# A four-layer graph network on eight cores: new order lists, and p·v + x of two more units on VectorE

## The chip, the cores and the metric

The kernel runs on all 8 cores of one Trainium2 chip. The metric is the device time of the slowest core, in microseconds. Each core works on its own eight graphs and sends nothing to the others; what they share is the memory.

## The reference

There are 64 graphs of 128 nodes with 256 features. Four layers follow each other, each with a residual sum and a layer norm over the features:

```
x = layernorm(x + hypergraph_conv(x, adj))      # hidden size 512, relu, layernorm inside, + x
x = layernorm(x + attention(x, adj))            # softmax over the nodes, elu
x = layernorm(x + tanh(gcn(x, adj) @ W + b))
x = layernorm(x + softmax(w) * (x @ Wv))        # w = scale * mask * sum(q * (adj @ k))
```

In the last layer `w` is one number per node, so the softmax gives one factor `p` per node. The last step is x + p·v, with v = x·Wv, then the layer norm, then the store to memory.

## The kernel before

Each core holds its eight graphs as four groups (g = 0 to 3) of two graphs (q = 0, 1), everything in on-chip memory. The work is cut into steps such as `px:2` or `norm1:3`, a name and a group. A step is a small function on one engine: it waits on semaphores, issues one to some twenty instructions and signals. The order in which each engine issues its steps is written out by hand in four lists, `PE_ORDER`, `DVE_ORDER`, `ACT_ORDER` and `POOL_ORDER` (lines 7 to 43), which `run` walks through (L1175). An engine never passes a step whose wait is open: what stands behind it waits too.

The loads are issued by SyncE in one fixed order (L321 to L338): first half of adjacency, x of group 0, the two halves of W1, x of group 1, W2, second half of adjacency, the other x, the small diagonal and node mask (both on `l_diag`), and then the weights of the later layers. Twenty-five `warm` matmuls without use for the result (L369) stand at the head of TensorE's list.

Steps at the head that matter here: `HT_of:g` (L670) turns adjacency into an incidence matrix, with `:2` and `:3` reading the second half. `B_inv:g` (L681, L683) and GpSimd's `HTB_of:g` (L1107) follow it, and `S_product:g` (L423) on TensorE needs them. `gamma_sums` (L618 to L625) needs W2, `W2_mean` (L375) on TensorE needs `gamma_sums`, and `W2_center` (L641) needs `W2_mean`; `S_product:3` waits for `W2_center` also. `loops` (L660) waits for the diagonal and the node mask. `px_low:1` (L730) releases the group 1 product `h_a:1`/`h_b:1` (L358).

In the last layer the last group is split into two units of one graph, so there are five units (i = 0 to 4, `UNITS`, L84). For a unit TensorE makes `u` and `v` (L577, L590, both recorded at L358), VectorE makes `w` (`uz`, L859), TensorE turns it into a row (`wrows`, L597), VectorE takes the maximum (`w_max`, L867 or L870), ScalarE the exponentials (`e_row` L1038, `e_col` L1030) and VectorE the factor p (`p_of`, L876 and L879). Then comes x + p·v:

- units 2, 3, 4: `v3` on VectorE, one instruction per graph (L889), with the statistics of the layer norm behind it (L756, L759)
- units 0, 1 (`V3_APART`): `pv` on ScalarE multiplies by p (L1046), `pv_sum` on GpSimd adds x (L1098), and `v3_stat` on VectorE takes the statistics alone

GpSimd's `scale3` (L1144 to L1151) makes the factors of the norm, and `norm3` applies them, on VectorE (L781) for the graphs named in the last entry of `ON_DVE` and on ScalarE (L1068) for the others. SyncE stores group 0, 1 and 2 with one transfer of 256 KB each, as soon as both graphs of the group are normed, and the graphs of group 3 with one of 128 KB each, strictly in this order (L339 to L345).

Of the kernel before, what the change touches and what calls it, by code (L numbers as in the profile page):

```python
# [5 lines left out]
GROUP = 2  # L6
PE_ORDER = """
    warm:0 warm:1 warm:2 warm:3 warm:4 warm:5 warm:6 warm:7 warm:8 warm:9 warm:10 warm:11 warm:12 warm:13 warm:14
    warm:15 warm:16 warm:17 D_cols:0 D_cols:1 S_product:0 D_rows:0 warm:18 D_rows:1 warm:19 warm:20 px:0 S_product:1
    warm:21 warm:22 h_a:0 px:1 h_b:0 h_a:1 warm:23 W2_mean h_b:1 warm:24 S_product:2 S_product:3 y:0 D_rows:2 ss:0  # L10
    W2_beta px:2 D_rows:3 ss:1 qk_product wa_product h_a:2 py:0 h_b:2 px:3 y:1 x1T:0 h_a:3 wh:0 py:1 wh1_rows:0 h_b:3
    ss:2 y:2 x1T:1 hp:0 wh:1 py:2 wh1_rows:1 y:3 ss:3 nx:0 hp:1 x1T:2 py:3 agg:0 wh:2 x1T:3 wh1_rows:2 wh:3 hp:2
# [15 lines left out]
    small_loads S_of:0 px_high:0 S_of:1 W1_high r_a:0 px_high:1 adjTm_of:0 r_b:0 r_sq:0 r_b:1 r_a:1 W2_high S_of:2  # L28
    S_of:3 r_sq:1 beta_row h_mean2:0 px_high:2 r_a:2 uv_raw UV_high r_b:2 px_high:3 norm0:0 r_sq:2 h_mean2:1 x1_copy:0
    r_a:3 wh_cols:0 score_of:0 adjTm_of:1 r_b:3 e_exp:0 norm0:1 wh_scaled:0 h_mean2:2 x1_copy:1 h_exp:0 adjTm_of:2  # L30
    r_sq:3 wh_cols:1 ATd_of:0 score_of:1 e_exp:1 norm1:0 h_mean2:3 wh_scaled:1 norm0:2 adjTm_of:3 nx_copy:0 x1_copy:2
    ATd_of:1 h_exp:1 norm0:3 tanh:0 wh_cols:2 x1_copy:3 score_of:2 e_exp:2 wh_scaled:2 norm1:1 wh_cols:3 h_exp:2
# [6 lines left out]
    identity HTB_of:2 HTB_of:3 sq_sum:0 sq_sum:1 xb_of:0 h_rstd:0 W2_low r_low_b:1 xb_of:1 scale0:0 xb_of:2 r_low_b:2  # L39
    h_rstd:1 sq_sum:2 xb_of:3 AT_of:0 scale0:1 r_low_b:3 h_rstd:2 deg_rsqrt sq_sum:3 scale1:0 scale0:2 h_rstd:3 UV_low  # L40
    scale0:3 scale1:1 AT_of:1 scale2:0 scale1:2 scale1:3 scale2:1 scale2:2 scale2:3 pv_sum:0 scale3:0 pv_sum:1
    scale3:1 scale3:2 scale3:3 scale3:4
# [1184 lines left out]
```

## Time and profile before

| | us |
|---|---|
| median of 3 runs (103.89 to 104.3) | 103.93 |
| profiled execution | 104.95 |
| its span on the slowest core (core 3) | 103.1 |
| its spans on the eight cores | 100.8 to 103.1 |

The span goes from the first to the last instruction of a core, so 1.85 us of the profiled execution's time lie around it. Engines are PE (TensorE matmul), PEld (its weight loads), DVE (VectorE), ACT (ScalarE), POOL (GpSimd), SP (SyncE); an engine's letter q (SPq) marks its queue issuing DMAs.

### The profile page before, as it was taken

What the parts mean: (1) busy time and instruction counts of PE and PEld (TensorE: products, weight loads), DVE (VectorE), ACT (ScalarE), POOL (GpSimd) and SP (SyncE); (2) the same over time, 40 slices, a digit from 0 to 9 for tenths busy, and PEclk for the clock granted to TensorE, in tenths of its full rate; (3) what the DMA queues carried; (4) which work ended last, traced back from release to release, by engine and by line L of the source; (5) the groups of instructions that cost most, each with busy time, mean ns of one, the idle gap of its engine ahead of it and who ended that gap; (6) DMA issues with size and microseconds to landing.
All of it is one profiled execution on the core that took longest, in us unless ns stands there. A gap on an engine that the chain in (4) does not pass through costs nothing.

```text
span 103.1 us, 1986 instructions; the slowest of 8 cores (100.8 to 103.1 us)
## 1 busy us (share of the span) xinstructions
PE 91.6 (89%) x614; PEld 84.6 (82%) x614; DVE 76.2 (74%) x277; ACT 62.4 (61%) x164; POOL 53.4 (52%) x100
## 2 busy tenths in 40 slices
PE   5999999979999999999999999899999999996000
PEld 5999999968999999899899886578998899995000
DVE  1039169698598996592796698798999998899910
ACT  1301560599302975387948939899938696887500
POOL 2000000453999996995899953714081427744720
PEclk9999999999999999999999999999999999999955
DMA  0968999882000000000000000000000000020273
GB/s 10 124 70 236 270 311 183 178 254 96 14 0 0 6 0 0 3 0 6 3 0 0 0 0 0 3 0 0 6 0 0 0 0 3 0 94 14 105 136 68
DMA packets 5291, 5.65 MB, mean 55 GB/s; under 512 B 1184, under 2 KB 4256, under 8 KB 5280
## 3 DMA queue, kind: packets, MB, share of 16 engines
q1 hardware_dynamic: 4848, 5.52, 22.5%
q8 instruction: 5, 0.08, 0.3%
q10 hardware_dynamic: 432, 0.01, 0.2%
q14 instruction: 6, 0.05, 0.1%
HBM read 4.47 MB, written 1.05 MB: 54 GB/s over the span
## 4 chain that ended last, share of the span: by engine, by line
PE 61%; DVE 11%; DMA 9%; SPq 8%; ACT 3%; issue 2%; POOLq 1%; POOL 0%; DVEq 0%; ACTq 0%
PE ps L358 13%; PE ps L364 12%; DMA nmask<-in_nodemask_t 9%; PE ps L498 9%; SPq L325 4%; PE ps L567 4%; PE ps L518 3%; PE ps L512 3%; PE ps L495 3%; PE ps L552 3%; PE ps L545 3%; DVE bn L756 2%; PE ps L398 2%; PE ps L449 2%; DVE VY L889 2%
## 5 line engine op out<-in xcount | busy, mean ns | idle before, releaser
L1144 POOL TENSOR_TENSOR vare<-mv,eps 128x2 f32<-128x2 f32 (+1 forms) x17 | 3.9, 228 | 19.3 <-DVE mv L759 19.3
L756 DVE BATCH_NORM_STATS2 bn<-VY 128x6 f32<-128x256 f32 x32 | 12.0, 415 | 0.3 <-POOL VY L1098 0.2
L1148 POOL TENSOR_TENSOR rstd<-vare,neg_half 128x2 f32<-128x2 f32 (+1 forms) x17 | 11.8, 695 | 0.1
L969 ACT ACTIVATE r<-ps,b_sb 128x256 f32<-128x256 f32 x16 | 6.5, 467 | 6.5 <-PE ps L358 5.6
L1107 POOL TENSOR_TENSOR HTB<-HTx,Binv 128x256 f32<-128x256 f32 x2 | 1.2, 614 | 17.8 <-DVE Binv L681 17.8
L358 PE MATMUL ps<-wuv_hi,FT_hi 128*128 128x256 f32 x32 | 10.0, 314 | 0.0
L1051 ACT ACTIVATE X<-VY,nmr,rstd 128x256 f32<-128x256 f32 x12 | 7.2, 598 | 4.6 <-POOL nmr L1151 4.5
L369 PE MATMUL ps<-ones 128*128 128x128 f32 x50 | 8.8, 337 | 1.1 <-DVE ones L608 1.1
L369 PEld LDWEIGHTS ps<-ones 128*128 128x128 f32 x50 | 8.2, 251 | 1.1 <-DVE ones L608 1.1
L358 PE MATMUL ps<-wuv_lo,FT_hi 128*128 128x256 f32 x32 | 8.9, 279 | 0.0
L358 PE MATMUL ps<-wuv_hi,FT_lo 128*128 128x256 f32 x32 | 8.9, 279 | 0.0
L364 PE MATMUL ps<-raw_gat,FTP 128*128 128x258 f32 x32 | 7.8, 386 | 0.2 <-ACT FTP L941 0.2
L364 PE MATMUL ps<-raw_gcn,FTP 128*128 128x256 f32 x32 | 7.7, 382 | 0.0
L358 PE MATMUL ps<-FT_hi,w_hi 128*128 128x256 f32 x24 | 7.5, 314 | 0.0
L498 PE MATMUL ps<-w_hi,r_hi 128*128 128x258 f32 x24 | 7.0, 294 | 0.0
L1130 POOL TENSOR_TENSOR VY<-VY 128x512 f32<-128x512 f32 x4 | 5.3, 1331 | 3.3 <-ACT VY L984 3.3
L364 PEld LDWEIGHTS ps<-raw_gat,FTP 128*128 128x128 f32 x32 | 5.8, 189 | 1.4 <-ACT FTP L941 0.7
L498 PE MATMUL ps<-w_lo,r_hi 128*128 128x258 f32 x24 | 6.8, 283 | 0.0
L498 PE MATMUL ps<-w_hi,r_lo 128*128 128x258 f32 x24 | 6.8, 283 | 0.0
L358 PE MATMUL ps<-FT_lo,w_hi 128*128 128x256 f32 x24 | 6.8, 282 | 0.0
L358 PE MATMUL ps<-FT_hi,w_lo 128*128 128x256 f32 x24 | 6.7, 280 | 0.0
L364 PEld LDWEIGHTS ps<-raw_gcn,FTP 128*128 128x128 f32 x32 | 5.8, 190 | 0.9 <-ACT FTP L945 0.3
(156 smaller groups left out, 297.9 us busy)
## 6 DMA issues: line engine op xcount, KB each, us to landing
out_x<-X SPq DMA_DIRECT2D x3, 256.0 KB, 3.9
adjT<-in_adj_t SPq DMA_DIRECT2D x2, 256.0 KB, 6.5
X<-in_x SPq DMA_DIRECT2D x2, 256.0 KB, 9.5
raw_w<-in_w_t SPq DMA_DIRECT2D x2, 256.0 KB, 10.0
raw_w<-in_w_t SPq DMA_DIRECT2D x1, 512.0 KB, 7.7
X<-in_x SPq DMA_DIRECT2D x1, 512.0 KB, 8.8
raw_qk_t<-in_wqk_t SPq DMA_DIRECT2D x1, 512.0 KB, 12.5
raw_gat_t<-in_gat_w_t SPq DMA_DIRECT2D x1, 256.0 KB, 11.3
```

The source lines that it names most:

```text
L325: sp.dma_start(flat_x[:, G:2 * G, :], x[:, G:2 * G, :]).then_inc(l_x[1], 16)
L358: last = mm(dst, left(s, k), right(w, k), start=k == 0 and n == 0, stop=k == KD - 1 and n == len(PARTS) - 1)
L364: last = mm(dst, left(k), right(k), start=k == 0, stop=k == KD - 1)
L369: mm(ps[:, SPARE, 0:N], ones[:], ones[:], start=True, stop=True)
L498: last = mm(dst, R[s][:, g, k, q, :], W2[w][:, k, :], start=k == 0 and n == 0, stop=k == KH - 1 and n == len(PARTS) - 1)
L567: mm(rows_of(g, 0)[:, q, :], adjTm[:, g, q, :], X[:, g, q, :], start=True, stop=True).then_inc(s_zps, 1)
L756: T.bn_stats(bn6[:, layer, g, q, :], V[:, g, q, :]).then_inc(s_bn[layer], 1)
L969: last = A(r[:, g, m, :, :].rearrange("p q n -> p (q n)"), ps[:, 2 * g + 1 - m // 2, m % 2 * G * N:(m % 2 + 1) * G * N], ACT.Relu, bias=b1 ...
L1051: A(X[:, g, q, :], V[:, g, q, :], ACT.Identity, scale=rstd[:, layer, g, q:q + 1], bias=nmr[:, layer, g, q:q + 1]).then_inc(s_xna[layer], 1)
L1130: P.tensor_tensor(sq[:, g, 0:2, :, :], sq[:, g, 0:2, :, :], sq[:, g, 2:4, :, :], ALU.add).then_inc(s_sqhalf, 1)
L1144: P.tensor_tensor(vare[:, layer, g, cols], mv[:, layer, g, cols, 1], eps[:, cols], ALU.add).then_inc(s_vare[layer], 1)
L1148: P.tensor_tensor(rstd[:, layer, g, cols], vare[:, layer, g, cols], neg_half[:, cols], ALU.pow).then_inc(s_rstd[layer], 1)
```

## The change

Three things change. All four order lists are written anew. `V3_APART` is gone, with `pv`, `pv_sum` and `v3_stat`: units 0 and 1 take the same `v3` on VectorE as the others. And in layer 4 the norm of graph 0 of groups 0 and 1 goes from ScalarE to VectorE; its steps `norm3:0` and `norm3:1` stand near the end of VectorE's list, behind `v3:4`. The set of TensorE steps is the same.

```diff
 PE_ORDER = """
...
-    warm:15 warm:16 warm:17 D_cols:0 D_cols:1 S_product:0 D_rows:0 warm:18 D_rows:1 warm:19 warm:20 px:0 S_product:1
-    warm:21 warm:22 h_a:0 px:1 h_b:0 h_a:1 warm:23 W2_mean h_b:1 warm:24 S_product:2 S_product:3 y:0 D_rows:2 ss:0
+    warm:15 warm:16 warm:17 warm:18 D_cols:0 warm:19 S_product:0 warm:20 D_rows:0 D_cols:1 warm:21 warm:22 px:0
+    warm:23 S_product:1 D_rows:1 warm:24 h_b:0 px:1 h_a:0 W2_mean h_b:1 h_a:1 S_product:2 S_product:3 y:0 D_rows:2
...
-    wh1_rows:3 nx:1 z:0 x3T:0 agg:1 hp:3 nx:2 u:0 agg:2 v:0 nx:3 wrows:0 x3T:1 agg:3 z:1 u:1 x3T:2 v:1 wrows:1 z:2
-    x3T:3 u:2 z:3 u:3 wrows:2 u:4 wrows:3 v:2 wrows:4 v:3 v:4
+    wh1_rows:3 nx:1 z:0 x3T:0 agg:1 hp:3 nx:2 u:0 agg:2 v:0 nx:3 wrows:0 x3T:1 agg:3 z:1 u:1 x3T:2 v:1 z:2 wrows:1
+    x3T:3 u:2 z:3 u:3 wrows:2 v:2 wrows:3 u:4 v:3 wrows:4 v:4
 DVE_ORDER = """
-    const w_cols HT_of:0 B_inv:0 HT_of:1 HTB_early:0 B_inv:1 D_early:0 D_early:1 HTB_early:1 PT_of:0 PT_of:1 W1_low
-    HT_of:2 px_low:1 gamma_sums B_inv:2 loops HT_of:3 B_inv:3 W2_center beta_sums D_inv mask_of:0 PT_of:2 b2_halved
...
+    const HT_of:0 w_cols HT_of:1 B_inv:0 HTB_early:0 B_inv:1 D_early:0 HTB_early:1 PT_of:0 mask_of:0 D_early:1 PT_of:1
+    W1_low gamma_sums px_low:1 HT_of:2 B_inv:2 HT_of:3 B_inv:3 W2_center beta_sums r_high_b:1 D_inv r_high_a:1
...
-    p_of:0 v2:3 v2_stat:3 uz:1 norm2:3 w_max:1 x3_low:2 v3_stat:0 p_of:1 x3_low:3 uz:2 uz:3 w_max:2 v3_stat:1 uz:4
-    p_of:2 w_max:3 v3:2 p_of:3 w_max:4 v3:3 p_of:4 v3:4 norm3:2 norm3:4
+    v2:3 v2_stat:3 uz:1 x3_low:2 p_of:0 norm2:3 v3:0 w_max:1 x3_low:3 uz:2 p_of:1 uz:3 w_max:2 v3:1 p_of:2 w_max:3
+    uz:4 v3:2 p_of:3 w_max:4 v3:3 p_of:4 v3:4 norm3:0 norm3:1 norm3:2 norm3:4
 ACT_ORDER = """
...
-    ATd_of:3 norm1:3 tanh:2 norm2:1 nx_copy:3 x3_high:1 e_row:0 e_col:0 tanh:3 norm2:2 z_of:1 pv:0 x3_high:2 norm2:3
-    e_row:1 e_col:1 x3_high:3 z_of:2 pv:1 z_of:3 norm3:0 e_row:2 e_col:2 e_col:3 e_row:3 norm3:1 e_col:4 e_row:4
+    nx_copy:2 norm1:3 tanh:2 norm2:1 nx_copy:3 x3_high:1 e_col:0 tanh:3 norm2:2 z_of:1 x3_high:2 e_row:0 norm2:3
+    adjTm_of:3 x3_high:3 z_of:2 e_col:1 e_row:1 z_of:3 norm3:0 e_col:2 e_row:2 e_row:3 e_col:3 norm3:1 e_row:4 e_col:4
     norm3:2 norm3:3
...
-    ON_DVE = (((0,),)*4, ((0,),)*4, ((0,),)*4, ((),(),(0,),(1,)))
+    ON_DVE = (((0,),) * 4, ((0,),) * 4, ((0,),) * 4, ((0,), (0,), (0,), (1,)))
-    V3_APART = (0, 1)
...
-                    pe.wait_ge(s_pv if 0 in V3_APART else s_v3, G)
+                    pe.wait_ge(s_v3, G)
...
-            def v3_stat(i):
-                statistics(3, i, s_pvx, V3_APART.index(i))
...
             def v3(i):
...
                     T.scalar_tensor_tensor(V[:, g, q, :], v_of(g, q), pcol[:, g, q:q + 1], X[:, g, q, :],
                                            ALU.mult, ALU.add).then_inc(s_v3, 1)
-                statistics(3, g, s_v3, g - len(V3_APART), graphs)
+                statistics(3, g, s_v3, graphs=graphs)
...
-            def pv(i):
-                g, graphs = UNITS[i]
-                act.wait_ge(s_pcol, i + 1)
-                for q in graphs:
-                    act.wait_ge(s_v, each(g, q))
-                    A(V[:, g, q, :], v_of(g, q), ACT.Copy, scale=pcol[:, g, q:q + 1]).then_inc(s_pv, 1)
...
-            def pv_sum(i):
-                g, graphs = UNITS[i]
-                pool.wait_ge(s_pv, each(V3_APART.index(i), graphs[-1]))
-                P.tensor_tensor(V[:, g, :, :], V[:, g, :, :], X[:, g, :, :], ALU.add).then_inc(s_pvx, G)
```

## Rows read from the trace of the kernel before

**Rows 1.** Spans and mean granted clock, of three of the eight cores.
```profile
core 2: 102.2 us, clock 0.967
core 3: 103.1 us, clock 0.974
core 5: 100.9 us, clock 0.976
```

**Rows 2.** Waits of core 3, TensorE: engine, line, releaser, us in total, times, longest.
```profile
PE ps L423 <- DVE raw_w2c L641: 0.6, 1, 0.6
PE ps L545 <- ACT VY L1011: 0.5, 1, 0.5
PE ps L567 <- DVE X L764: 0.2, 1, 0.2
PE ps L364 <- ACT FTP L941: 0.2, 1, 0.2
```

**Rows 3.** Timeline of core 3, head: start, us, engine, line, op, idle before.
```profile
19.03 0.17 DVE L660 TENSOR_SCALAR no_loop<-diag 128x8 f32<-128x8 f32 x1 [0.79 <-DMA nmask<-in_nodemask_t]
...
19.78 1.65 DVE L641 SCALAR_TENSOR_TENSOR raw_w2c<-raw_w,gamma_sb,ps 128x256 f32<-128x256 f32 x4
...
21.58 0.69 PE L423 MATMUL ps<-HTx,HTB 128*128 128x130 f32 x4 [0.64 <-DVE raw_w2c L641]
```

**Rows 4.** Timeline of core 2, TensorE, `D_cols:0`, its first useful step.
```profile
7.88 0.95 PE L407 MATMUL ps<-w_one,HTx 128*128 128x2 f32 x8
```

**Rows 5.** Timeline of core 3, VectorE, from `v3_stat:0` on.
```profile
87.11 0.76 DVE L756 BATCH_NORM_STATS2 bn<-VY 128x6 f32<-128x256 f32 x2 [0.20 <-POOL VY L1098]
...
90.38 0.48 DVE L859 CUSTOM_DVE_ANT_0 VY<-ps,VY,smask 128x256 f32<-128x256 f32 x1 [0.65 <-PE ps L358]
...
92.94 0.86 DVE L889 SCALAR_TENSOR_TENSOR VY<-ps,pcol,X 128x256 f32<-128x256 f32 x2
...
93.72 0.74 DVE L756 BATCH_NORM_STATS2 bn<-VY 128x6 f32<-128x256 f32 x2
```

**Rows 6.** Timeline of core 3, VectorE, its last three instructions.
```profile
97.45 0.18 DVE L759 BATCH_NORM_AGGREGATE mv<-bn 128x2 f32<-128x6 f32 x1
97.55 0.38 DVE L781 TENSOR_SCALAR X<-VY,mv,rstd 128x256 f32<-128x256 f32 x1
98.65 0.41 DVE L781 TENSOR_SCALAR X<-VY,mv,rstd 128x256 f32<-128x256 f32 x1 [0.71 <-POOL rstd L1148]
```

**Rows 7.** Timeline of core 3, ScalarE and GpSimd in the last layer.
```profile
87.05 0.47 ACT L1030 ACTIVATE ecol<-wcol,nwmax 128x1 f32<-128x1 f32 x2
...
88.38 0.85 ACT L1046 ACTIVATE VY<-ps,pcol 128x256 f32<-128x256 f32 x2
...
89.43 1.29 POOL L1098 TENSOR_TENSOR VY<-VY,X 128x512 f32<-128x512 f32 x1
89.54 0.60 ACT L1024 ACTIVATE VY<-ps 128x512 f32<-128x512 f32 x1 [0.32 <-PE ps L567]
```

**Rows 8.** Timeline of core 3, SyncE's queue: the fifth load and the last three stores.
```profile
2.61 3.87 SPq L325 DMA_DIRECT2D X<-in_x  x1
...
97.96 0.33 SPq L342 DMA_DIRECT2D out_x<-X  x1
98.34 1.07 SPq L345 DMA_DIRECT2D out_x<-X  x2
```

**Rows 9.** Half microseconds of core 3: busy (count) by engine, clock, DMA share, GB/s.
```profile
98.50:99.00 0.50, 0.00 (x0) 0.00 (x0) 0.35 (x1) 0.00 (x0) 0.11 (x1) 0.50 0.41 164
...
99.50:100.00 0.50, 0.00 (x0) 0.00 (x0) 0.00 (x0) 0.00 (x0) 0.00 (x0) 0.50 1.20 100
...
101.50:102.00 0.50, 0.00 (x0) 0.00 (x0) 0.00 (x0) 0.00 (x0) 0.00 (x0) 0.50 0.21 31
```

**Rows 10.** The same of core 5.
```profile
97.00:97.50 0.50, 0.00 (x0) 0.00 (x0) 0.30 (x1) 0.00 (x0) 0.00 (x0) 0.50 0.93 365
...
98.50:99.00 0.50, 0.00 (x0) 0.00 (x0) 0.00 (x0) 0.00 (x0) 0.00 (x0) 0.50 0.21 43
```

More of the change, by code:

```diff
@@ L8 @@
     warm:0 warm:1 warm:2 warm:3 warm:4 warm:5 warm:6 warm:7 warm:8 warm:9 warm:10 warm:11 warm:12 warm:13 warm:14
-    warm:15 warm:16 warm:17 D_cols:0 D_cols:1 S_product:0 D_rows:0 warm:18 D_rows:1 warm:19 warm:20 px:0 S_product:1
-    warm:21 warm:22 h_a:0 px:1 h_b:0 h_a:1 warm:23 W2_mean h_b:1 warm:24 S_product:2 S_product:3 y:0 D_rows:2 ss:0
-    W2_beta px:2 D_rows:3 ss:1 qk_product wa_product h_a:2 py:0 h_b:2 px:3 y:1 x1T:0 h_a:3 wh:0 py:1 wh1_rows:0 h_b:3
-    ss:2 y:2 x1T:1 hp:0 wh:1 py:2 wh1_rows:1 y:3 ss:3 nx:0 hp:1 x1T:2 py:3 agg:0 wh:2 x1T:3 wh1_rows:2 wh:3 hp:2
@@ L13 @@
-    wh1_rows:3 nx:1 z:0 x3T:0 agg:1 hp:3 nx:2 u:0 agg:2 v:0 nx:3 wrows:0 x3T:1 agg:3 z:1 u:1 x3T:2 v:1 wrows:1 z:2
-    x3T:3 u:2 z:3 u:3 wrows:2 u:4 wrows:3 v:2 wrows:4 v:3 v:4
+    warm:15 warm:16 warm:17 warm:18 D_cols:0 warm:19 S_product:0 warm:20 D_rows:0 D_cols:1 warm:21 warm:22 px:0
+    warm:23 S_product:1 D_rows:1 warm:24 h_b:0 px:1 h_a:0 W2_mean h_b:1 h_a:1 S_product:2 S_product:3 y:0 D_rows:2
+    ss:0 W2_beta px:2 qk_product h_b:2 D_rows:3 h_a:2 ss:1 px:3 wa_product py:0 y:1 h_a:3 x1T:0 h_b:3 py:1 wh:0 ss:2
@@ L15 @@
+    wh1_rows:0 y:2 x1T:1 hp:0 ss:3 wh:1 py:2 wh1_rows:1 y:3 nx:0 x1T:2 hp:1 py:3 agg:0 wh:2 x1T:3 wh1_rows:2 wh:3 hp:2
+    wh1_rows:3 nx:1 z:0 x3T:0 agg:1 hp:3 nx:2 u:0 agg:2 v:0 nx:3 wrows:0 x3T:1 agg:3 z:1 u:1 x3T:2 v:1 z:2 wrows:1
+    x3T:3 u:2 z:3 u:3 wrows:2 v:2 wrows:3 u:4 v:3 wrows:4 v:4
 """
 DVE_ORDER = """
-    const w_cols HT_of:0 B_inv:0 HT_of:1 HTB_early:0 B_inv:1 D_early:0 D_early:1 HTB_early:1 PT_of:0 PT_of:1 W1_low
-    HT_of:2 px_low:1 gamma_sums B_inv:2 loops HT_of:3 B_inv:3 W2_center beta_sums D_inv mask_of:0 PT_of:2 b2_halved
@@ L19 @@
-    PT_of:3 h_var:0 smask_cols r_high_a:1 r_high_b:1 r_low_a:1 px_low:2 y_of:0 mask_of:1 v0:0 degrees r_high_a:2
-    r_high_b:2 px_low:3 wa_cols norm0:0 r_low_a:2 h_var:1 y_of:1 v0:1 r_high_a:3 e_mask:0 r_low_a:3 norm0:1 r_high_b:3
-    e_rec:0 h_var:2 y_of:2 v1_pos:0 v1:0 v0:2 e_mask:1 norm1:0 e_rec:1 h_var:3 norm0:2 y_of:3 v0:3 v1_pos:1 agg_b:0
+    const HT_of:0 w_cols HT_of:1 B_inv:0 HTB_early:0 B_inv:1 D_early:0 HTB_early:1 PT_of:0 mask_of:0 D_early:1 PT_of:1
+    W1_low gamma_sums px_low:1 HT_of:2 B_inv:2 HT_of:3 B_inv:3 W2_center beta_sums r_high_b:1 D_inv r_high_a:1
@@ L22 @@
+    b2_halved PT_of:2 mask_of:1 h_var:0 px_low:2 PT_of:3 r_low_a:1 y_of:0 v0:0 wa_cols px_low:3 loops r_high_b:2
+    degrees norm0:0 h_var:1 y_of:1 r_high_a:2 v0:1 r_low_a:2 r_high_b:3 r_high_a:3 e_mask:0 norm0:1 e_rec:0 r_low_a:3
+    h_var:2 v1_pos:0 y_of:2 v1:0 v0:2 e_mask:1 smask_cols norm1:0 norm0:2 e_rec:1 h_var:3 y_of:3 v0:3 agg_b:0 v1_pos:1
     norm0:3 v1:1 e_mask:2 v2:0 e_rec:2 v2_stat:0 norm1:1 v1_pos:2 norm2:0 e_mask:3 v1:2 e_rec:3 x3_low:0 norm1:2
-    agg_b:1 v1_pos:3 v1:3 v2:1 v2_stat:1 agg_b:2 norm1:3 uz:0 norm2:1 v2:2 v2_stat:2 w_max:0 x3_low:1 agg_b:3 norm2:2
@@ L24 @@
-    p_of:0 v2:3 v2_stat:3 uz:1 norm2:3 w_max:1 x3_low:2 v3_stat:0 p_of:1 x3_low:3 uz:2 uz:3 w_max:2 v3_stat:1 uz:4
-    p_of:2 w_max:3 v3:2 p_of:3 w_max:4 v3:3 p_of:4 v3:4 norm3:2 norm3:4
+    agg_b:1 v1_pos:3 v1:3 v2:1 v2_stat:1 norm1:3 agg_b:2 uz:0 norm2:1 v2:2 v2_stat:2 x3_low:1 w_max:0 agg_b:3 norm2:2
+    v2:3 v2_stat:3 uz:1 x3_low:2 p_of:0 norm2:3 v3:0 w_max:1 x3_low:3 uz:2 p_of:1 uz:3 w_max:2 v3:1 p_of:2 w_max:3
+    uz:4 v3:2 p_of:3 w_max:4 v3:3 p_of:4 v3:4 norm3:0 norm3:1 norm3:2 norm3:4
@@ L26 @@
 """
 ACT_ORDER = """
[L28 to L32, printed above, removed]
@@ L33 @@
-    score_of:3 norm2:0 nx_copy:1 ATd_of:2 e_exp:3 x3_high:0 wh_scaled:3 norm1:2 h_exp:3 z_of:0 tanh:1 nx_copy:2
-    ATd_of:3 norm1:3 tanh:2 norm2:1 nx_copy:3 x3_high:1 e_row:0 e_col:0 tanh:3 norm2:2 z_of:1 pv:0 x3_high:2 norm2:3
-    e_row:1 e_col:1 x3_high:3 z_of:2 pv:1 z_of:3 norm3:0 e_row:2 e_col:2 e_col:3 e_row:3 norm3:1 e_col:4 e_row:4
+    small_loads S_of:0 px_high:0 S_of:1 W1_high px_high:1 r_b:0 r_a:0 r_sq:0 r_a:1 S_of:2 S_of:3 r_b:1 r_sq:1
+    h_mean2:0 W2_high px_high:2 adjTm_of:0 uv_raw beta_row r_b:2 UV_high px_high:3 r_a:2 r_sq:2 h_mean2:1 norm0:0
@@ new lines @@
+    x1_copy:0 r_a:3 r_b:3 r_sq:3 wh_cols:0 score_of:0 e_exp:0 norm0:1 adjTm_of:1 wh_scaled:0 h_mean2:2 x1_copy:1
+    h_exp:0 ATd_of:0 wh_cols:1 adjTm_of:2 score_of:1 ATd_of:1 norm1:0 e_exp:1 h_mean2:3 norm0:2 wh_scaled:1 nx_copy:0
+    ATd_of:2 ATd_of:3 h_exp:1 x1_copy:2 norm0:3 tanh:0 wh_cols:2 x1_copy:3 score_of:2 e_exp:2 wh_scaled:2 norm1:1
+    wh_cols:3 h_exp:2 score_of:3 norm2:0 nx_copy:1 e_exp:3 z_of:0 x3_high:0 wh_scaled:3 norm1:2 h_exp:3 tanh:1
+    nx_copy:2 norm1:3 tanh:2 norm2:1 nx_copy:3 x3_high:1 e_col:0 tanh:3 norm2:2 z_of:1 x3_high:2 e_row:0 norm2:3
@@ L38 @@
 POOL_ORDER = """
[L39 to L42, printed above, removed]
+    identity HTB_of:2 HTB_of:3 sq_sum:0 sq_sum:1 xb_of:0 xb_of:1 h_rstd:0 W2_low xb_of:2 r_low_b:1 AT_of:0 xb_of:3
+    scale0:0 h_rstd:1 sq_sum:2 AT_of:1 r_low_b:2 scale0:1 sq_sum:3 h_rstd:2 deg_rsqrt r_low_b:3 scale1:0 scale0:2
+    h_rstd:3 UV_low scale0:3 scale1:1 scale2:0 scale1:2 scale1:3 scale2:1 scale2:2 scale2:3 scale3:0 scale3:1 scale3:2
+    scale3:3 scale3:4
 """
@@ L247, in gnn_stack_kernel @@
         s_uvhi, s_uvlo, s_smask, s_loops = sem("s_uvhi"), sem("s_uvlo"), sem("s_smask"), sem("s_loops")
-        s_pv, s_pvx = (sem("s_pv"), sem("s_pvx")) if V3_APART else (None, None)
         s_HT, s_Binv, s_wBe, s_HTB, s_AT = sem("s_HT"), sem("s_Binv"), sem("s_wBe"), sem("s_HTB"), sem("s_AT")
@@ L257, in gnn_stack_kernel @@
         s_fthi = [sem(f"s_fthi{i}") for i in range(LAYERS)]
-        s_ftlo = {i: sem(f"s_ftlo{i}") for i in (0, 3)}
+        s_ftlo = [sem(f"s_ftlo{i}") for i in range(LAYERS)]
         s_bn = [sem(f"s_bn{i}") for i in range(LAYERS)]
@@ L890, in v3 @@
                                            ALU.mult, ALU.add).then_inc(s_v3, 1)
-                statistics(3, g, s_v3, g - len(V3_APART), graphs)
+                statistics(3, g, s_v3, graphs=graphs)
             run((const, gamma_sums, beta_sums, W2_center, b2_halved, wa_cols, smask_cols, loops, W1_low, HT_of, B_inv, D_inv, degrees,
                  PT_of, mask_of, px_low, x3_low, r_high_a, r_high_b, r_low_a, norm0, norm1, norm2, norm3, h_var, y_of,
-                 v0, e_mask, e_rec, v1_pos, v1, agg_b, v2, v2_stat, uz, w_max, p_of, v3, w_cols, HTB_early, D_early,
-                 v3_stat), DVE_ORDER)
+                 v0, e_mask, e_rec, v1_pos, v1, agg_b, v2, v2_stat, uz, w_max, p_of, v3, w_cols, HTB_early, D_early), DVE_ORDER)
         @block.scalar
@@ L1072, in _ @@
                  ATd_of, adjTm_of, r_a, r_b, r_sq, h_mean2, wh_cols, score_of, e_exp, wh_scaled, h_exp, tanh, z_of,
-                 e_col, e_row, pv, norm0, norm1, norm2, norm3), ACT_ORDER)
+                 e_col, e_row, norm0, norm1, norm2, norm3), ACT_ORDER)
         @block.gpsimd
@@ L1169, in v2 @@
                                 ).then_inc(s_v2p, G)
-            run((identity, pv_sum, W2_low, r_low_b, UV_low, HTB_of, AT_of, deg_rsqrt, xb_of, sq_sum, h_rstd, scale0, scale1,
+            run((identity, W2_low, r_low_b, UV_low, HTB_of, AT_of, deg_rsqrt, xb_of, sq_sum, h_rstd, scale0, scale1,
                  scale2, scale3, v2), POOL_ORDER)
```

## The prediction

> **What bounds the kernel now.** I read the spans of the cores first, then who TensorE waits for, then the timelines of the head and of the last 15 us, and last the DMA share by half microseconds.
>
> The slowest core is core 3 with 103.1 us, core 2 follows with 102.2 [rows 1]. TensorE's list is a solid block: from its first matmul on, its waits are 0.6, 0.5, 0.2 and 0.2 us, 1.5 us in all [rows 2]. So until its last products it sets the pace. On core 2, which has no wait in the head, the first useful step starts only at 7.88 [rows 4], behind the warm-up matmuls: there nothing can be gained by better waits.
>
> That pace ends at `uz:3`. VectorE idles 0.65 us for TensorE and starts `uz:3` at 90.38 [rows 5]; from there to the end of the last statistics (97.45 + 0.18 = 97.63) it has no wait that is marked [rows 6]. This is a chain of VectorE alone. Then GpSimd makes the last factors, VectorE's last norm runs 98.65 to 99.06 [rows 6], the last store is issued at 99.08 (98.34 + 1.07 less one issue of 0.33) [rows 8], and the span ends 4.0 us later. So the end is "TensorE until `uz:3`, VectorE until 97.63, norm, stores", and each part is reckoned by itself.
>
> **Head.** The new lists take two waits of core 3 away. `loops` held VectorE 0.79 us for the node mask, and behind it stood `HT_of:3` and `W2_center`, for which TensorE stood idle 0.64 us before `S_product:3` [rows 3]. Now `loops` is far behind. `gamma_sums` goes ahead of `px_low:1`, which lies some 0.7 us later for it (15.63 before), but TensorE has three more warm-ups in front of `h_b:0` and W2_mean, the first user, comes at about 17.1, when the sums are done (about 16.3). Without the wait `W2_center` ends near 19.9, and `S_product:3` is due at about 20.5. So 0.64 us are gained, plus some 0.2 us since `D_cols:1` no longer waits for `HT_of:1` directly behind `D_cols:0`. I take 0.85 us on core 3, from bounds 0 (the wait comes back at `W2_mean`) and 1.5 (all of [rows 2]). The slowest core gains at most 0.9, as core 2 takes its place at 102.2. The number of warm-ups is 25 on both sides, so their moves cost nothing in sum.
>
> **Middle.** The other waits of TensorE, 0.9 us before `wh:3`, `hp:2` and `z:0` [rows 2], hang on chains over ScalarE and VectorE whose order is the same in the new lists; I take 0, with bounds 0 and -0.9. The moves of `y:1`, `wh:0`, `py:1` shift TensorE's steps by one product and leave the suppliers at least 0.4 us each; 0 too, up to +0.5 if one of them comes late.
>
> **`v3:0`.** Before, `v3_stat:0` was two statistics pairs on VectorE. Now two passes of p·v + x are ahead of them. From the start of such a pair to the start of its statistics it is 93.72 - 92.94 = 0.78 us [rows 5]. It falls before `uz:3`, where VectorE has 0.65 and 0.20 us of idle time [rows 5]. The cover just holds 0.78. But `w_max:1` now stands behind `v3:0` and is done near 88.4 instead of 86.2. ScalarE then makes `e_col:1` (0.47) [rows 7] and `e_row:1` and comes to `z_of:3` at 89.9; before, it did so at 89.54 [rows 7]. `uz:3` needs `z_of:3`: 0.12 us later. If the cover fails, +0.3 more.
>
> **`v3:1`.** It stands behind `uz:3`, where VectorE is the chain: its two passes cost the full 0.78 us. `p_of:2`, `w_max:3` and `uz:4` only change places. Another 0.07 for `p_of:4`, which finds its `e_row:4` just in time. Sum up to the last statistics: 0.12 + 0.78 + 0.07 = +0.97 us. ScalarE loses the two `pv` (0.85 each) and GpSimd the two sums (1.29) [rows 7], all of it off this chain, so nothing comes back. Bounds +0.65 (if uz:3 comes earlier by the freed ScalarE) and +1.4.
>
> A word on that. While `pv_sum:1` ran (89.43 to 90.72) [rows 7], `uz:3` started at 90.38 and took its usual 0.48 [rows 5]. [...]
>
> **Norms.** `norm3:0`, `norm3:1`, `norm3:2` now stand behind `v3:4`. GpSimd needs from 97.63 to 98.65, 1.02 us, for the last factors, and one norm already lay in this gap, beginning 0.08 before it [rows 6]. Three norms at a pitch of 0.32 to 0.38 fill it to the brim: +0.0 to +0.1. I take 0.
>
> **Stores.** This is what the change does not hide. SyncE stores in the order of the groups, and group 0 now waits for `norm3:0`, so all five stores, 1.05 MB, start after VectorE's last statistics; before, two of the three 256 KB stores were long gone and 0.52 MB was left. Now:
> - New time of the last statistics: 97.63 - 0.85 + 0.97 = 97.75. First norm done 0.30 later (97.93 - 97.63), store issued at about 98.1. On core 3 the third store was issued at 97.96 [rows 8] and bytes move from about 98.7 [rows 9]: 0.8 us. So bytes from 98.9.
> - Duration of the bytes, lower bound: core 5 moved its 0.52 MB from 97.0 to 98.6 [rows 10], 1.6 us; twice that is 3.2. From the last byte to the end of the span it is 100.9 - 98.6 = 2.3. End: 98.9 + 3.2 + 2.3 = 104.4.
> - Upper bound: core 3 needed 98.7 to 101.6 for the same bytes, with 100 GB/s in its slow stretch [rows 9], 2.9 us, and 1.5 to the end. End: 98.9 + 5.8 + 1.5 = 106.2.
> - Five of eight cores look like core 5, three like core 3. Now all cores write twice as much at once. I take 105.2, some 0.8 above the lower end.
>
> The Trainium skill's HBM Reference, section "Specifications (TRN2)", gives each of two streaming cores of a pair about 358 GB/s. By that 1.05 MB takes 2.9 us, an estimate from that page, and the span would end near 104.1. Core 3's stretch at 100 GB/s [rows 9] is far below this share, so I stay above.
>
> Issuing can be the limit too. A store costs SyncE 0.33 and the next starts 0.38 later [rows 8]: the fifth goes out at 98.1 + 4 x 0.38 = 99.6 at the earliest. With the 4.0 us from last issue to end as now, that gives 103.6, a floor. In the head the fifth load in a row sat 3.87 us in the queue [rows 8]. Were it so here, the end would be 98.1 + 1.5 + 3.9 + 4.0 = 107.5; but three of these five stores have only half of the load's rows per transfer, so I give it little.
>
> **Sum.** Against the profiled execution: span 103.1 to 105.2, +2.1 us, which is -0.85 (head), +0.97 (VectorE), +2.0 (stores). Its time goes from 104.95 to 107.05. The median of the runs is 1.02 below the profiled execution, so 103.93 + 2.1 = 106.0. If the timed runs don't have the wait for the node mask, there is no 0.85 to gain: up to 106.9.
>
> **Rivals.**
> 1. The bytes of the stores hide behind their issue. Then the end is the floor, 103.6, +0.5 to +0.7: 104.5. For it: core 5's rate. Against it: 1.05 MB does not fit between 98.9 and 99.6 + 0.8 on any core.
> 2. The stores crowd the memory on all cores as on core 3, or the queue blocks: span 106.2 or more, time about 107.1. For it: the 100 GB/s. Against it: five cores don't show it, with half the bytes.
> 3. Not slower. TensorE's head decides: if the new lists remove all 1.5 us of waits [rows 2] and the 0.2 at `D_cols:1`, `uz:3` starts 1.7 earlier, the last statistics are 0.7 earlier than before (-1.7 + 0.97), and the five issues give 0.5 back (floor of rival 1): 103.93 - 0.2 = 103.7. It decides from 1.5 us of removed waits on the slowest core and bytes that hide. Against it: core 2 has no head wait to lose, and the middle chain is unchanged.
> 4. The change does not do what it says: if VectorE's added passes were covered (TensorE late by other reasons), +2.0 - 0.85 is left, 105.1, inside the first case's range.
>
> **How the numbers follow.** A difference under 0.5% (0.52 us) can't be told from none. The forecast, with rival 4 in it, 58%, 106.0 (own range 105.1 to 106.9); rival 1 15%, 104.5; rival 2 20%, 107.1; rival 3 7%, 103.7. The line of "slower" is 104.45: the forecast, rival 2 and a good half of rival 1 lie above it, 0.87; 0.09 within 0.5%; 0.04 faster. Range 104.4 to 107.5: it leaves out rival 3 and the blocked queue.
>
> **What would show it.** In the new profile: no wait of TensorE before L423 (head); `uz:3` with its 0.65 us of idle time nearly gone; a pair of L889 between `uz:3` and `uz:4`, and about 7.6 to 8.3 us from `uz:3` to the last statistics where it was 7.25; four L781 at the end, the first three inside GpSimd's gap; no store before the last statistics, all five issued within 1.6 us, DMA share near 1 for 3 us and more, and 5.5 us or more from the last statistics +0.3 to the end. It is wrong if the stores land within 4 us of the last issue, or if `uz:3` starts more than 1 us earlier on the slowest core.

## The result and the profile after

The changed kernel takes 107.02 us, median of 4 runs (106.62 to 107.25), against 104.12 us (103.89 to 104.44) for the kernel before on the same chip: a ratio of 1.0266 [1.0206, 1.0326]. It is 2.7% slower, 2.9 us between the medians. Ratios go by undisturbed runs alone: in some executions the cores of one die run slower, and those are left out. The same kernel run once more (below) gave 1.0264 [1.0209, 1.0319]. The profiled execution took 107.22 us with a span of 105.4, 1.8 around it as before; the span rose by 2.3 us.

The span and clock of three cores after, as in [rows 1]:

```profile
core 0: 105.3 us, clock 0.956
...
core 2: 105.4 us, clock 0.962
...
core 5: 102.1 us, clock 0.972
```

Six of the eight cores now lie above the slowest of before (103.1), and even core 5, the fastest, is 1.2 us longer than it was (100.9). The cost is on every core, not on one. The line of busy times of the slowest core, core 2:

```profile
PE 91.4 (87%) x614; PEld 83.7 (79%) x614; DVE 77.4 (73%) x283; ACT 60.6 (57%) x158; POOL 51.8 (49%) x98
```

TensorE does the same work and less of the span is its own: what grew lies behind it. That is to be read in VectorE's timeline. The columns are start, busy time, engine, line, operation, tiles, and the idle time before it. Here core 2 after, to be held against [rows 5] and [rows 6]:

```profile
86.02 0.87 DVE L883 SCALAR_TENSOR_TENSOR VY<-ps,pcol,X 128x256 f32<-128x256 f32 x2
...
89.97 0.48 DVE L856 CUSTOM_DVE_ANT_0 VY<-ps,VY,smask 128x256 f32<-128x256 f32 x1 [0.22 <-PE ps L355]
...
90.71 0.87 DVE L883 SCALAR_TENSOR_TENSOR VY<-ps,pcol,X 128x256 f32<-128x256 f32 x2
91.50 0.74 DVE L753 BATCH_NORM_STATS2 bn<-VY 128x6 f32<-128x256 f32 x2
...
96.73 0.17 DVE L876 TENSOR_TENSOR pcol<-ecol,prec 128x1 f32<-128x1 f32 x1 [0.20 <-DVE prec L873]
...
97.92 0.18 DVE L756 BATCH_NORM_AGGREGATE mv<-bn 128x2 f32<-128x6 f32 x1
98.01 1.56 DVE L778 TENSOR_SCALAR X<-VY,mv,rstd 128x256 f32<-128x256 f32 x4
```

Three things are to be seen. The first new pair of passes (86.02) lies in front of `uz:3`, and the idle time there fell from 0.65 to 0.22. The second (90.71) lies behind it, and from the start of `uz:3` to the end of the last statistics it is now 98.10 - 89.97 = 8.13 us, where it was 7.25; the value is 8.12 to 8.18 on all eight cores. And the last line holds four norms instead of two in GpSimd's gap; they end 1.47 us behind the statistics, where it was 1.43.

SyncE's queue on the same core, against [rows 8]:

```profile
98.42 1.34 SPq L339 DMA_DIRECT2D out_x<-X  x3
99.81 0.94 SPq L342 DMA_DIRECT2D out_x<-X  x2
```

All five stores leave behind the last statistics, one each 0.46 us. From the start of the last issue (99.81 + 0.94 less one issue of 0.45, so 100.30) to the end of the span it is 5.1 us, where it was 4.0. The bytes show in the half microseconds of core 2 (window, its length, then PE, PEld, DVE, ACT, POOL, the clock's columns, and last DMA share and GB/s), against [rows 9] and [rows 10]:

```profile
99.00:99.50 0.50, 0.00 (x0) 0.00 (x0) 0.38 (x2) 0.00 (x0) 0.13 (x1) 0.50 0.40 160
99.50:100.00 0.50, 0.00 (x0) 0.00 (x0) 0.08 (x1) 0.00 (x0) 0.00 (x0) 0.50 1.14 397
100.00:100.50 0.50, 0.00 (x0) 0.00 (x0) 0.00 (x0) 0.00 (x0) 0.00 (x0) 0.50 1.26 123
100.50:101.00 0.50, 0.00 (x0) 0.00 (x0) 0.00 (x0) 0.00 (x0) 0.00 (x0) 0.50 1.16 131
...
102.00:102.50 0.50, 0.00 (x0) 0.00 (x0) 0.00 (x0) 0.00 (x0) 0.00 (x0) 0.50 1.21 311
102.50:103.00 0.50, 0.00 (x0) 0.00 (x0) 0.00 (x0) 0.00 (x0) 0.00 (x0) 0.50 0.84 156
...
103.50:104.00 0.50, 0.00 (x0) 0.00 (x0) 0.00 (x0) 0.00 (x0) 0.00 (x0) 0.50 0.39 102
```

The DMA engines are full from 99.5 to about 103, with a stretch at 123 to 131 GB/s in the middle, like core 3's slow stretch of [rows 9]. From the last statistics to the end it is 105.4 - 98.1 = 7.3 us on this core, and 6.86 in the mean of the eight (5.74 to 7.89), where it was 5.14 (4.81 to 5.57).

The head, TensorE of core 2 after, against [rows 2] and [rows 3]. First the waits (total, times, longest), then three rows of the timeline:

```profile
PE ps L542 <- ACT VY L1004: 0.5, 1, 0.5
PE ps L372 <- DVE g_w L622: 0.4, 1, 0.4
PE ps L594 <- DVE wcol L856: 0.4, 1, 0.4
PE ps L361 <- ACT FTP L934: 0.2, 1, 0.2
PE ps L446 <- DMA X<-in_x: 0.2, 1, 0.2
PE ps L564 <- DVE X L761: 0.2, 1, 0.2
```

```profile
7.39 0.51 PE L404 MATMUL ps<-w_one,HTx 128*128 128x2 f32 x4
...
17.28 0.70 PE L372 MATMUL ps<-g_w,mean_all 128*128 128x256 f32 x2 [0.45 <-DVE g_w L622]
...
20.82 1.06 PE L420 MATMUL ps<-HTx,HTB 128*128 128x130 f32 x8
```

The wait before `S_product:3` is gone (no bracket in the last row), and a wait of 0.45 for the gamma sums stands at `W2_mean` instead. On core 0 another new one came, since `qk_product` now comes earlier than its weights:

```profile
PE ps L395 <- DMA raw_qk_t<-in_wqk_t: 1.4, 1, 1.4
```

The three old waits of the middle are there as before: 0.5, 0.2, 0.2. A wait of 0.4 to 0.5 for VectorE's `uz:4`, before `wrows:4` (L594), is new on all eight cores. It ends at 93.36 on core 2, behind `uz:3`, where TensorE no longer sets the pace.

### The profile page after: what moved, and what is told of

Same layout as the page of the kernel before. It is cut to its first block, busy times and chain, and to the rows that moved or that the text cites. A ratio compares the mean times of both kernels' runs of the same rounds, so it can differ in the third digit from the quotient of the medians.

```text
span 105.4 us, 1982 instructions; the slowest of 8 cores (102.1 to 105.4 us)
## 1 busy us (share of the span) xinstructions
PE 91.4 (87%) x614; PEld 83.7 (79%) x614; DVE 77.4 (73%) x283; ACT 60.6 (57%) x158; POOL 51.8 (49%) x98
## 4 chain that ended last, share of the span: by engine, by line
PE 63%; DMA 12%; DVE 11%; ACT 3%; issue 2%; SPq 2%; POOLq 1%; POOL 0%; DVEq 0%; ACTq 0%
PE ps L355 16%; PE ps L361 12%; DMA raw_w<-in_w_t 12%; PE ps L495 8%; PE ps L564 4%; PE ps L515 3%; PE ps L509 3%; PE ps L492 3%; PE ps L542 3%; PE ps L549 3%; DVE VY L883 2%; DVE bn L753 2%; PE ps L446 2%; PE ps L395 2%; PE ps L503 1%
```

## The experiments

Two theories had to be told apart. **T**: the loss is the late stores, because their group waits for a norm that now stands behind everything, and about a third of it is the pass added to VectorE's last chain; the head gives nothing back in the median. **Rivals**: the VectorE passes carry most of the loss; or the stores are limited by the number of their issues rather than by when their bytes may start; or the head gains and something else eats the gain. In the table "chain" is from the start of `uz:3` to the end of the last statistics, "rest" is from there to the end of the span, mean of eight cores of the profiled execution. Each ratio is against runs of the kernel before made beside that kernel (104.1 to 104.6 in the median), so it is not the quotient by the first row's time.

| kernel | time, us | ratio to before, 95% | chain | rest |
|---|---|---|---|---|
| before | 104.12 | 1 | 7.25 | 5.14 |
| after | 107.02 | 1.0266 [1.0206, 1.0326] | 8.13 | 6.86 |
| after, once more | 106.75 | 1.0264 [1.0209, 1.0319] | 8.13 | 7.17 |
| after, norms of g0, g1 back on ScalarE | 104.47 | 1.0006 [0.9968, 1.0043] | 8.13 | 4.94 |
| before, norms moved only | 106.29 | 1.0196 [1.0089, 1.0303] | 7.25 | 6.40 |
| before, v3 passes only | 106.57 | 1.0192 [1.0052, 1.0332] | 8.22 | 4.84 |
| new lists up to the last layer, old end | 103.91 | 0.9977 [0.9933, 1.0020] | 7.26 | 5.08 |
| after, norms earlier | 104.85 | 1.0061 [1.0024, 1.0098] | 8.60 | 5.05 |
| after, groups 0, 1 not stored | 105.34 | 1.0118 [1.0082, 1.0155] | 8.13 | 5.86 |
| after, groups 0 to 2 in one transfer | 106.02 | 1.0183 [1.0132, 1.0234] | 8.13 | 6.56 |
| after, groups 0 to 2 in thirds | 107.39 | 1.0302 [1.0233, 1.0371] | 8.13 | 7.51 |
| new lists, old end, group 2's norm on ScalarE | 103.16 | 0.9915 [0.9885, 0.9946] | 7.26 | 4.28 |
| the last and the v3 passes | 104.10 | 0.9991 [0.9960, 1.0022] | 8.21 | 4.09 |
| the last but one and eps on VectorE | 103.07 | 0.9906 [0.9872, 0.9940] | 7.26 | 4.35 |

**The norms, from both sides.** One takes them out of the changed kernel, the other puts them alone into the kernel before.

```diff
 # after, norms back
-    ON_DVE = (((0,),) * 4, ((0,),) * 4, ((0,),) * 4, ((0,), (0,), (0,), (1,)))
+    ON_DVE = (((0,),) * 4, ((0,),) * 4, ((0,),) * 4, ((), (), (0,), (1,)))
 # before, norms only
-    p_of:2 w_max:3 v3:2 p_of:3 w_max:4 v3:3 p_of:4 v3:4 norm3:2 norm3:4
+    p_of:2 w_max:3 v3:2 p_of:3 w_max:4 v3:3 p_of:4 v3:4 norm3:0 norm3:1 norm3:2 norm3:4
-    ON_DVE = (((0,),)*4, ((0,),)*4, ((0,),)*4, ((),(),(0,),(1,)))
+    ON_DVE = (((0,),)*4, ((0,),)*4, ((0,),)*4, ((0,),(0,),(0,),(1,)))
```

> The changed kernel with one part undone: in layer 4 the norm of graph 0 of groups 0 and 1 goes back to ScalarE, so the stores of groups 0 and 1 can start early. Theory A (the bunched stores cost some 2 us, VectorE's two extra passes some 1 us): 2 us faster than the changed kernel, ratio to the kernel before 1.005 to 1.012 (+0.5 to +1.3 us); last statistics about 8.1 to 8.5 us after uz:3 (ScalarE has one more norm in front of e_col:2), two L342-like issues left behind the last statistics, bytes of only 0.52 MB there. Rival B (the time is lost in the order lists in front, the stores hide): no more than 0.5 us off the changed kernel, ratio 1.02 or more.

> The kernel before with one part of the change alone: the norms of graph 0 of groups 0 and 1 on VectorE behind v3:4, lists otherwise as before. Theory A: VectorE's chain keeps its 7.25 us from uz:3 to the last statistics, all five stores come after it, +1.7 to +2.5 us, ratio 1.016 to 1.024. Rival B (the queue issues them in time and only the issues count): +0.5 us, ratio 1.005.

With the norms back the loss is gone: 1.0006 [0.9968, 1.0043], 2.6% under the changed kernel though every VectorE pass is still there. That is more than was expected (1.005 to 1.012): the longer chain, 8.13, should have left part of the loss; it is taken up again below. The norms alone bring 1.0196 [1.0089, 1.0303], as expected, with a wide interval. The timeline of core 2 in the kernel before with the norms moved has the same two signs, four norms and the stores behind them, at an unchanged chain of 97.73 + 0.18 - 90.67 = 7.24:

```profile
90.67 0.48 DVE L859 CUSTOM_DVE_ANT_0 VY<-ps,VY,smask 128x256 f32<-128x256 f32 x1 [0.64 <-PE ps L358]
...
97.73 0.18 DVE L759 BATCH_NORM_AGGREGATE mv<-bn 128x2 f32<-128x6 f32 x1
97.83 1.56 DVE L781 TENSOR_SCALAR X<-VY,mv,rstd 128x256 f32<-128x256 f32 x4
```

**The passes alone**, in the kernel before.

```diff
-    V3_APART = (0, 1)
+    V3_APART = ()
     # v3_stat:0, v3_stat:1 become v3:0, v3:1; pv:0, pv:1, pv_sum:0, pv_sum:1 go
```

> The kernel before with one part of the change alone: units 0 and 1 get p times v plus x on VectorE in one pass (v3:0 and v3:1 where v3_stat:0 and v3_stat:1 stood), norms and stores as before. Theory A: only the pair behind uz:3 counts, 0.78 us, plus up to 0.2: ratio 1.007 to 1.010, and uz:3 to last statistics 8.0 to 8.2 us where it was 7.25. Rival C (VectorE is full all through the last 15 us, both pairs count): +1.6 us, ratio 1.015. Rival D (taking ScalarE's and GpSimd's steps away gives it back): ratio 1.00.

The chain is 8.22, +0.97. The time, 1.0192, has too wide an interval to size anything; its profiled execution lost some 5 us on core 0 ahead of `uz:3`, which chain and rest leave out. The same edit was therefore made again on a quieter base, below.

**The front of the new lists, the old end.** Each engine's list is the new one up to its last layer and the old one from there (VectorE from `v2_stat:2` on, for one).

> The new order lists up to the last layer's units (TensorE up to v:1, VectorE up to v2_stat:2, ScalarE up to x3_high:1, GpSimd up to scale2:3), then the old tail with pv, pv_sum, v3_stat and the norms as before. Theory A: only the waits of TensorE in the head change; 0 to 0.85 us faster by how often the node mask or the second adjacency half come late, ratio 0.993 to 1.000. Rival B (the lists in front cost time, W2_mean and px:1 wait for W2 and x): ratio 1.005 or more.

0.9977 [0.9933, 1.0020]: the head is worth nothing that can be told from zero, at most 0.7 us. Part of the reason is in the starts. Where TensorE has no wait in the head, `D_cols:0` to `uz:3` takes 81.6 us before and 81.3 after, most of the difference being the one warm-up that the new list has ahead of `D_cols:0` and not behind it. But `D_cols:0` itself starts anywhere from 6.5 to 8.1 us, core by core and run by run, behind the eighteen warm-ups of the old list, and from 6.7 to 8.3 behind the nineteen of the new one. A core that starts late can be the slowest without any wait: core 2 at 7.88 [rows 4] has none in the head and is the second slowest. Against this stands that in two profiles with the old list (before, and before with the norms moved) the slowest core was one with a wait before `S_product:3`, 0.6 and 1.4 us. So why taking that wait away gives so little in the timed runs is argued here and not shown.

**Where in the stores the time goes.** The changed kernel without the stores of groups 0 and 1 (its output lacks them), and with the three large stores joined or cut another way.

```diff
 # groups 0, 1 not stored
+                if g == NG - 2:
                 sp.dma_start(out[:, g * G:(g + 1) * G, :], X[:, g, :, :]).then_inc(s_stored, 16)
 # one transfer, behind the loop (the line in it goes)
-                sp.dma_start(out[:, g * G:(g + 1) * G, :], X[:, g, :, :]).then_inc(s_stored, 16)
+            sp.dma_start(out[:, 0:(NG - 1) * G, :], flat_x[:, 0:(NG - 1) * G, :]).then_inc(s_stored, 16)
 # thirds of the partitions, behind the loop (the line in it goes)
+            for low, high in ((0, 48), (48, 96), (96, 128)):
+                sp.dma_start(out[low:high, 0:(NG - 1) * G, :], flat_x[low:high, 0:(NG - 1) * G, :]).then_inc(s_stored, 16)
```

> The changed kernel without the stores of groups 0 and 1 (their results are not written, all else is): 0.52 MB left behind the last statistics where it was 1.05. Theory A (bytes): last statistics to end comes back to about 5.1 us, as in the kernel before, from 6.9 (mean of the cores): 1.7 to 2 us faster than the changed kernel, ratio to the kernel before about 1.006 to 1.01. Rival B (a store behind the last norm is slow whatever else is written, by the receipt): less than 0.5 us back.

> The changed kernel, but groups 0, 1 and 2 are stored by one transfer of 768 KB behind norm3:2 in place of three of 256 KB: the same bytes at nearly the same moment, three issues in place of five. Theory A (the bytes set the end): no gain, 0 to 0.5 us slower than the changed kernel since the first bytes start 0.6 us later, last statistics to end 7 us. Rival B (SyncE's issues one behind the other set the end): the last issue goes out some 0.7 to 0.9 us earlier, and so does the end, about 106.2.

> The changed kernel, with groups 0 to 2 stored behind norm3:2 by three transfers of a third of the partitions each, rows of 6 KB, in place of three transfers of one group each, rows of 2 KB: as many transfers and bytes as the changed kernel, rows as in f1_one_store. If the length of the rows makes f1's bytes fast, its rates stay at 400 GB/s and more and last statistics to end is 6.9 us or less although the first byte is 0.7 us later and five transfers are issued; if the number of transfers does, rates fall to 100 to 300 GB/s and it is 7.4 us or more.

Without 0.52 MB of stores the rest is 5.86, not the 5.1 that was expected, and the time is 1.0118. The last issue starts only 0.2 us nearer to the last statistics (2.0 behind them against 2.2, on core 2), so it is not the number of issues that gives this back. So the bytes of groups 0 and 1 account for about 1.0 of the 1.7 us (6.86 to 5.86), and the remaining 0.7 (5.86 to 5.14) for something that my expectation had left out: the store of group 2 itself leaves later. Its norm used to stand first behind the last statistics, and now it is the third; with the norms of groups 0 and 1 back on ScalarE it is the first again, and the rest is 4.94. SyncE of core 2 in the kernel without the first two stores shows it, issued 1.11 us behind the last statistics (96.71 + 0.18 = 96.89); in [rows 8] it is 0.33 (97.96 against 97.63):

```profile
98.00 0.36 SPq L340 DMA_DIRECT2D out_x<-X  x1
98.41 0.93 SPq L343 DMA_DIRECT2D out_x<-X  x2
```

One transfer for three takes 1.0183 [1.0132, 1.0234] against the changed kernel's 1.0266 and 1.0264: 0.8% less, with intervals that touch. It starts 0.8 us later (1.10 behind the last statistics on core 2 against 0.32), so neither theory fits. Theory A expected no gain. Rival B expected the last issue 0.7 to 0.9 us earlier, and it is 0.2 earlier (1.98 behind the last statistics against 2.20). Its half microseconds on core 2:

```profile
99.50:100.00 0.50, 0.00 (x0) 0.00 (x0) 0.04 (x1) 0.00 (x0) 0.00 (x0) 0.50 0.00 0
100.00:100.50 0.50, 0.00 (x0) 0.00 (x0) 0.00 (x0) 0.00 (x0) 0.00 (x0) 0.50 1.08 455
100.50:101.00 0.50, 0.00 (x0) 0.00 (x0) 0.00 (x0) 0.00 (x0) 0.00 (x0) 0.50 1.01 418
101.00:101.50 0.50, 0.00 (x0) 0.00 (x0) 0.00 (x0) 0.00 (x0) 0.00 (x0) 0.50 1.13 455
```

In its first two or three full half microseconds it moves 393 to 479 GB/s on the eight cores, where the three had 123 to 397 on core 2. It has three times the row length per partition, a third of the transfers. The version in thirds has the same long rows in as many transfers as before, each over a third of the partitions, and is not faster (1.0302, rest 7.51, rates of 150 to 380). So row length alone does not make it fast; whether it is the number of transfers or the spread over partitions isn't separated.

**The norms earlier.** If a late start is the cost, norms that stand earlier in VectorE's list must win it back, and cost their own time on the chain.

```diff
-    uz:4 v3:2 p_of:3 w_max:4 v3:3 p_of:4 v3:4 norm3:0 norm3:1 norm3:2 norm3:4
+    uz:4 norm3:0 v3:2 p_of:3 w_max:4 v3:3 norm3:1 p_of:4 v3:4 norm3:2 norm3:4
```

> The changed kernel with norm3:0 moved in front of v3:2 and norm3:1 behind v3:3 in VectorE's list, both still on VectorE. Theory A: each lengthens VectorE's chain by 0.32 us (8.13 to about 8.8 us), but the stores of groups 0 and 1 leave 6 and 2 us before the end: last statistics to end back to about 5.2 us, in sum 1.0 to 1.4 us faster than the changed kernel, ratio about 1.013 to 1.017. Rival B (the norms on VectorE cost by themselves): as slow as the changed kernel or slower.

The chain is longer by 0.47 us and the rest shorter by 1.8; the time falls from 1.0264 to 1.0061 [1.0024, 1.0098], further than expected (1.013 to 1.017) and than the 1.3 us that these two figures give.

**The same lesson on group 2.** In the kernel before, its store too waits for a VectorE norm behind the last statistics. Its norm goes to ScalarE, which is idle then. The base is the kernel with the new lists and the old end.

```diff
-    ON_DVE = (((0,),)*4, ((0,),)*4, ((0,),)*4, ((),(),(0,),(1,)))
+    ON_DVE = (((0,),)*4, ((0,),)*4, ((0,),)*4, ((),(),(),(1,)))
```

> The new order lists in front with the old tail, and one step further than the kernel before: the norm of graph 0 of group 2 also on ScalarE, which is idle there, so that the third 256 KB store is issued some 0.7 us earlier, before the last statistics. Theory A: VectorE's chain stays 7.25 us, last statistics to end falls from 5.1 to 4.5 to 4.8 us, ratio to the kernel before 0.992 to 0.997. Rival: the last store's own latency is the end whatever is ahead of it, then 4.9 to 5.1 and ratio 0.998.

0.9915 [0.9885, 0.9946]: faster than both kernels, by under 1% against the one before. Its base had 0.9977, so this one edit is worth 0.6%, and the rest falls from 5.08 to 4.28, a little more than expected. ScalarE of core 2 has done both norms of group 2 (first row, from 94.96 on) before the last statistics end at 96.50, in time that it had idle; the second row is the norm of the first graph of group 3. So only 0.26 MB is left to store:

```profile
94.96 1.09 ACT L1068 ACTIVATE X<-VY,nmr,rstd 128x256 f32<-128x256 f32 x2 [0.29 <-POOL nmr L1151]
96.31 0.60 ACT L1068 ACTIVATE X<-VY,nmr,rstd 128x256 f32<-128x256 f32 x1 [0.25 <-POOL nmr L1151]
```

**Controls.** The changed kernel again; the passes on the faster base; and, on that base too, the eps sum of the last unit on VectorE instead of GpSimd.

> The changed kernel once more, unaltered, beside the others of this call so that they can be compared on one chip. Every theory: ratio 1.020 to 1.032 as in its first runs, last statistics to end 6.9 us as a mean of the cores.

> f5_norm2_act (new lists in front, old tail, all norms of groups 0 to 2 on ScalarE) with one part of the change put in: units 0 and 1 get p times v plus x on VectorE in one pass, at the places of v3_stat. It repeats e4_v3_only on a base with little scatter. Theory A: VectorE's chain 8.1 to 8.25 us where f5 has 7.26, and uz:3 up to 0.25 later, +0.85 to +1.2 us against f5, ratio to the kernel before 1.000 to 1.004. Rival C (both pairs count in full): +1.6 us or more, ratio 1.007.

> f5_norm2_act with the sum of variance and eps of the last unit on VectorE behind its statistics, so that GpSimd has only the power left before the last norm. From the last statistics to the last norm 1.02 us before; VectorE's instruction takes 0.1 to 0.2 us and GpSimd's 0.27 with its hand-over goes: 0.15 to 0.3 us earlier. Theory A (the last norm sets the end): 0.1 to 0.3 us faster than f5, ratio 0.988 to 0.991. Rival (the bytes of the third store in front of the last ones set the end): same as f5.

The passes on the quiet base make the chain 8.21 instead of 7.26, +0.95, and the time 0.9991 [0.9960, 1.0022] against 0.9915 [0.9885, 0.9946]: +0.76%, 0.8 us. So of the loss of 2.7% the norms' place makes 2.0% to 2.6% and the passes 0.8%, and the front of the lists gives 0.2% that can't be told from zero. The parts sum to 2.5% to 3.1%. By them the changed kernel with its norms back should take about 1.005; it took 1.0006 [0.9968, 1.0043], a difference within the intervals of the parts. Core 2 with the passes:

```profile
89.47 0.48 DVE L858 CUSTOM_DVE_ANT_0 VY<-ps,VY,smask 128x256 f32<-128x256 f32 x1 [0.41 <-PE ps L357]
90.22 0.86 DVE L888 SCALAR_TENSOR_TENSOR VY<-ps,pcol,X 128x256 f32<-128x256 f32 x2
...
97.50 0.18 DVE L758 BATCH_NORM_AGGREGATE mv<-bn 128x2 f32<-128x6 f32 x1
```

The eps sum changes nothing that can be told: 0.9906 [0.9872, 0.9940], the last norm ends 1.27 behind the statistics instead of 1.35, less than the 0.15 to 0.3 us that was expected.

## The prediction against the runs, step by step

**The end and its sum.** Forecast 106.0 in 104.4 to 107.5, measured 107.0 in the median; slower, as the likeliest case said, but just above that case's own range (105.1 to 106.9) and nearest in number to rival 2's 107.1. The span's sum (+2.1 forecast, +2.3 measured) came out closer than its parts: the last statistics of the slowest core ended at 98.10 instead of 97.75, and the rest was 7.30 instead of 7.45, two misses of opposite sign.

**Head, -0.85: the term that failed.** The wait before `S_product:3` is gone, as forecast. The wait at `W2_mean`, the lower bound's reason, came in part (0.45 on core 2), and `qk_product` moved ahead of its load, 1.4 us on core 0, was not on my list at all. The front of the new lists alone measured 0.9977 [0.9933, 1.0020], a gain of 0.2 us and at most 0.7. The term was read off one execution's slowest core, and the next execution has another one; that this is why it does not show in the median is likely and not shown. The 106.9 that the prediction gave for this case is where the time lies.

**Middle, 0: right**, the same three waits; the new one at `wrows:4` lies behind `uz:3`.

**`v3:0`, +0.12: wrong in size, small.** `uz:3` starts 0.17 us behind the end of TensorE's last product for it before and 0.18 after; `z_of:3` did not hold it. That VectorE's idle time covers the 0.78 held: 0.43 of it came out of the 0.65 before `uz:3`; for the rest there were the 0.20 before `v3_stat:0` [rows 5], which the new row at 86.02 no longer has, and smaller gaps.

**`v3:1`, +0.78, and `p_of:4`, +0.07: right in the sum, not in the split.** From `uz:3` on the forecast was +0.85, measured +0.88. The passes are 0.79 from start to statistics (90.71 to 91.50), and in the kernel before with the passes alone the stretch from `uz:3` to `v3:2` grows by 0.78 (2.56 to 3.34). In the changed kernel it grows by 0.69 only, so the places of `p_of:2`, `w_max:3` and `uz:4`, put at nothing, give 0.09 back. From `v3:3` to `v3:4` it is 1.60 instead of 1.43 (96.47 - 95.04), so `p_of:4` costs 0.17 and not 0.07. Nor is it `e_row:4` that it waits for: that is done on ScalarE at 95.90, and the wait of 0.20 stands between `p_of:4`'s two instructions; the traces do not show why. On the base with little scatter +0.95 of chain gave 0.8 us of time. GpSimd's sums are gone and the chain is longer by what was added to it, so nothing came back. `uz:3` takes 0.48 beside `pv_sum:1` [rows 5] and 0.48 without it (the row at 89.97). The Trainium skill's page SBUF — State Buffer, section "SBUF: two separate sides", has a VectorE instruction and a GpSimd one lock each other out when the former runs in a two-port mode, or has two SBUF inputs while the latter reads SBUF; `uz:3` reads one of its two inputs from PSUM (the `ps` in its row), and these two rows agree with that.

**Norms in GpSimd's gap, 0: right**, +0.04 to +0.05 at the last norm.

**Stores, +2.0: right in kind and near in size.** The first profile of the changed kernel has +1.7 in the mean of the cores and +1.8 on the slowest, the second +2.0 in the mean (7.17). In time the norms were worth 2.6% (1.0266 to 1.0006), the other way round 2.0%. The spread between these I can't settle. The share of group 2's own lateness (0.7) stood nowhere in my sum as such: I had let the first store leave 0.8 before the first bytes, and had not asked which norm the last large store waits for. By the Trainium skill's HBM Reference, section "Specifications (TRN2)", each of two streaming cores of a pair gets about 358 GB/s; the one joined store went at 393 to 479 in half microseconds, the three on core 2 at 123 to 397 in turn. The cores' times have no common zero in these traces, so whether a neighbour was writing in the same half microsecond isn't shown.

**The rivals.** Bytes that hide behind the issues (104.5): false, with fewer bytes and nearly the same late issue the time fell by 1.4% (1.0266 to 1.0118). Crowding on all cores or a blocked queue (107.1): near in number. Stretches of 100 to 170 GB/s are there on core 2 and its neighbours, while core 5 stays at 281 to 389 until its last bytes and has a rest of 5.74. The blocked queue is not there: five issues took 98.42 to 100.75, none longer than 0.45. The reason given against it did not hold, though: the fifth load is x of group 1, with the same rows and 256 KB as each of the three large stores, and not with twice their rows. Not slower by the head: false. That the added passes do nothing: false for `v3:1`, true for `v3:0`.
